# One decoder layer with a mixture of MLP and KAN experts: attention set up in one block each, KAN chunks, first KAN loads and last KAN round in another order

## The chip, the cores and the metric

The kernel runs on one core of a Trainium2 chip. The metric is the device time of one execution in microseconds. The kernel before took 2317.84, 2323.81 and 2324.31 us in three runs, median 2323.81.

The engines are named as in the profile: PE is TensorE (matmul), DVE is VectorE, ACT is ScalarE, POOL is GpSimd, SP is SyncE, which issues most of the DMAs.

## The reference

The input x is 2048 rows (4 batches of 512) of 256 values. Cut to what matters:

```python
x = x + self_attention(layernorm(x), ln_scale, ln_bias, w_qkv, w_proj, b_proj)     # 16 heads of 16; norms once more inside
x = x + cross_attention(layernorm(x), ctx, mask, Wq, bq, Wk, bk, Wv, bv, Wo, bo)   # keys and values from ctx
h = layernorm(x)
w = top_2_of_8(softmax(h @ gate_W))
mlp_e = gelu(h @ mlp_W1[e] + b1) @ mlp_W2[e] + b2                # 4 experts, 256 -> 1024 -> 256
kan_e = basis(norm(basis(norm(h)) @ W0[e] + b0)) @ W1[e] + b1    # 4 experts, basis: 1 - tanh((v - grid) / 2) ** 2 on 8 grid points
x = x + sum over e of w[e] * expert_e(h)
```

## The kernel before, in words

Everything is float32 in accuracy: an operand is split into a high part (fp32r) and a low part (the rest), and a product is three matmuls: high by high, high by low, low by high. "Casting" a weight makes its high part, `low_part` and the POOL subtractions make low parts.

**Attention** (`attention`, L82) is called twice, for self and for cross attention. Each call has two blocks; a block ends when all engines are through. The first (from L262 on) loads weights, makes their high parts (ACT, L362) and low parts (POOL, L377), norms the first batch (DVE) and prepares the constant rows: KT holds 96 rows of keys and 32 marker rows for each head, which POOL sets to one (L372) and DVE multiplies by a selection (L336). For cross attention PE transposes the weights there (L300, L307) and ACT copies them out. V and `max_cols` are cleared by POOL too. Both calls allocate KT, V and `max_cols` anew.

The second block does the work. Each engine has a `prepare()` (the prologue, a written list of items) and a `step(b, g)` for each batch b and each of four groups g of heads. Items are named by kind: T transposes the source (PE), read by ACT (L710, L712), low part by POOL (L458); K and Q are the projections (L553); KD and QD spread them over the heads (L568); V are the values (L561); M puts the maxima into rows of QT (L578, L728); MT transposes the mask. `scores` (L608) run two ahead of the `maximum` of DVE (self L834, cross L831 with the mask's bias added). A step has eight units u, each with transposed scores (L620), exponentials on ACT (L739) and the weighted values (L633). In self attention the norms of the 12 tiles behind the first batch stand in one piece in DVE's `prepare()` (`norms_of(…, range(TT, NT), …)`). In cross attention POOL converts the four mask tiles (L468, `convert_mask`) behind the second K's low part and ahead of the second Q's.

**KAN weights** are split into high and low parts in DRAM, in 32 chunks per expert, by `KanSplit`: SP loads a raw chunk (L1309), POOL makes high and low (`cut`, L1340, L1343), SP stores both (L1316). Two high/low rooms and four raw rooms exist. Chunks 0 to 15 of each expert are cut during self attention, in units 1, 2, 3 and 7 of each step; 16 to 31 in the MLP.

**MLP** (`mlp_experts`, L1346): 16 turns, four experts by four batches. In the first four turns POOL also makes the low part of the router's input for the batch (`router.low_part`, L1040), which PE waits for at the start of the turn. POOL's order there: `split_weights(0)` (L1431, L1433), `low_part` of batches 1, 2 and 3, all 16 cuts, `split_weights(1)`. SP's order: raw chunks (`split.begin`), MLP weights (L1391, L1395), stores of the chunks (`split.move`).

**KAN** (`kan_experts`, L1640): 19 groups of 256 routed rows. For a group: take its rows (`taken`, SP L1713), transpose (L1826), affine (L1898), basis of 2 x 8 functions (ACT L1784/L1787, DVE L1886/L1889), first layer (U0 = 4 units), `layer_norm` (L1927 to L1935), transposes (L1837), `h1_affine` (L1908), basis, second layer (U1 = 8 units), output (L1956), scatter by POOL (L1762). Both layers' matmuls have line L1815. In the loop `first_layer(turn)` runs beside the second layer of the turn before, so PE always has one of the two. Three rooms (`ROOMS`) hold basis units. The last group's norm, its token, affine and basis stand behind the output of the group before.

Of the kernel before, what the change touches and what calls it, by code (L numbers as in the profile page):

```python
# [7 lines left out]
F32 = mybir.dt.float32  # L8
# [57 lines left out]
def attention(nc, cross, X, psum, const, dram, load_constants=None, prepare_constants=None, store=None):  # L66
# [87 lines left out]
    with ExitStack() as ctx:  # L154
# [19 lines left out]
        KT = sb("KT", [P, H, S], F32R)  # L174
        QT = sb("QT", [P, HP, S], F32R)
        V = sb("V", [P, TT, H, PAD])
        V_next = Z
        neg_max = sb("neg_max", [P, 2, TT, 4])
        max_cols = sb("max_cols", [P, TT, P], F32R)
# [6 lines left out]
        weights_in, small_in, wo_cleared, wo_placed = (sem(n) for n in ("weights_in", "small_in", "wo_cleared", "wo_placed"))  # L186
        w_full, w_high, w_low, w_transposed = (sem(n) for n in ("w_full", "w_high", "w_low", "w_transposed"))
        x_rest_in = sem("x_rest_in")
        prep, cleared, x_in, wo_in, const_in = sem("prep"), sem("cleared"), sem("x_in"), sem("wo_in"), const["in"]
        new_stats = sem("new_stats")  # L190
        stats_steps = []
# [21 lines left out]
        w_all = room[:, 0:KC * 3 * D].rearrange("p (c e) -> p c e", c=KC)  # L213
        wo_pad = room[:, 1536:2560].rearrange("p (g e) -> p g e", g=HG)
        wo_cols = room[:, 2560:3584].rearrange("p (c h d) -> p c h d", c=KC, h=H)
        if cross:
            w_nat = [mask[:, i, :].bitcast(F32).rearrange("p (c d) -> p c d", c=KC) for i in range(4)]
# [39 lines left out]
        weights = [wq, wk, wv, (wo_h, wo_l)]  # L257
        if cross:
            wide = [w_all[:, :, i * D:(i + 1) * D] for i in range(3)] + [wo_pad]
        else:  # L260
            wide = [w_all.rearrange("p c (e w) -> p c e w", w=3)[:, :, :, i] for i in range(3)] + [wo_pad]
        with nc.Block() as block:  # L262
            @block.sync
            def _(sp):
                def load(dst, src, loaded):
                    with nc.allow_non_contiguous_dma(reason="the biases and gains, once"):
                        sp.dma_start(dst, src).then_inc(loaded, 16)

                if cross:
                    load(CTX[:], dram["ctx"].rearrange("(b t p) d -> b p t d", b=B, p=P)[0], ctx_in)  # L270
                    for i, name in enumerate(("Wq", "Wk", "Wv", "Wo")):
                        load(w_nat[i], dram[name].rearrange("(c p) d -> p c d", p=P), weights_in)
                    for i, name in enumerate(("bk", "bq")):
                        load(bias_kq[:, :, i], dram[name].rearrange("(c p) -> p c", p=P), small_in)
                    load(bias_v[:], dram["bv"].partition_broadcast(P), small_in)
                    load(bias_out[:], dram["bo"].partition_broadcast(P), small_in)
                else:
                    x_rows = dram["x"].rearrange("(t p) d -> p t d", p=P)
                    load(X[:, 0:TT, :], x_rows[:, 0:TT, :], x_in)
                    load(w_all, dram["w_qkv"].rearrange("(c p) e -> p c e", p=P), weights_in)  # L280
                    sp.wait_ge(wo_cleared, 1)
                    rows = dram["w_proj"].rearrange("(g j d) e -> j d g e", g=HG, j=4)
                    for j in range(4):
                        load(wo_pad[PAD * j:PAD * j + HD], rows[j], wo_in)
                    for i, name in enumerate(("ln_scale", "ln_bias")):
                        load(ln_affine[:, i, :], dram[name].rearrange("(c p) -> p c", p=P), small_in)
                    load(bias_out[:], dram["b_proj"].partition_broadcast(P), small_in)
                    load_constants(sp)
                    load(X[:, TT:NT, :], x_rows[:, TT:NT, :], x_rest_in)
                sp.wait_ge(small_in, 16 * (4 if cross else 3))  # L290

            @block.tensor
            def _(pe):
                if not cross:
                    return
                pe.wait_ge(weights_in, 16 * 4)
                for i in range(3):
                    for c in range(KC):
                        for e in range(KC):
                            ins = pe.transpose(psum[:, i, (c * KC + e) * P:(c * KC + e + 1) * P],  # L300
                                               w_nat[i][:, e, c * P:(c + 1) * P], const["ident"])
                    ins.then_inc(w_transposed, 1)
                pe.wait_ge(wo_placed, 1)
                for g in range(HG):
                    for e in range(KC):
                        n = g * KC + e
                        ins = pe.transpose(psum[:, 4 + n // 4, (n % 4) * P:(n % 4 + 1) * P],  # L307
                                           wo_cols[:, e, 4 * g:4 * g + 4, :].rearrange("p h d -> p (h d)"),
                                           const["ident"])
                ins.then_inc(w_transposed, 1)  # L310

            @block.vector
            def _(dve):
                if not cross:
                    dve.memset(wo_pad, 0.0).then_inc(wo_cleared, 1)
                    dve.wait_ge(x_in, 16)
                settled = Count(dve, stats_step)
                if cross:
                    statistics(dve, settled, 0, range(NT))
                else:  # L320
                    norms_of(dve, settled, range(TT), X1)
                for t in range(TT):
                    ins = applied(dve, LN - 1, Z[:, t, :], X[:, t, :] if cross else X1[:, t, :], 0, t)
                    ins.then_inc(z_ready, 1) if t == TT - 1 else settled.link(ins)
                settled.settle()
                stats_steps.append(settled.n)
                if cross:
                    dve.wait_ge(small_in, 16 * 4)
                    dve.tensor_scalar(bias_kq[:, :, 1], bias_kq[:, :, 1], SCORE_SCALE, None, ALU.mult).then_inc(prep, 1)

                dve.wait_ge(cleared, 1)
                if not cross:
                    dve.wait_ge(const_in, 16 * 3)
                for j in range(4):
                    rows = KT[96:P, :, :].rearrange("p (g j) s -> p g j s", j=4)[:, :, j, :]
                    dve.tensor_scalar(rows, rows.bitcast(F32), const["select_max"][96:P, j:j + 1], None,  # L336
                                      ALU.mult).then_inc(prep, 1)
                dve.wait_ge(prep, 4 + cross)
                dve.wait_ge(z_ready, 1)

            @block.scalar
            def _(act):
                if cross:

# [10 lines left out]
                for i, ((hi, _), one) in enumerate(zip(weights, wide)):  # L355
# [4 lines left out]
                    elif i == 3:  # L360
                        act.wait_ge(wo_in, 64)
# [1743 lines left out]
```

## Time and profile before

| what | value |
|---|---|
| three runs | 2317.84, 2323.81, 2324.31 us |
| the profiled execution's own time | 2321.04 us |
| its span in the profile | 2319.2 us |
| mean granted PE clock | 0.956 |
| PE busy | 2069.6 us, 89% |
| DVE / ACT / POOL busy | 63% / 49% / 29% |
| self attention, cross attention, MLP, KAN begin at | 0, 440, 927, 1376 us |

The profile lists for each instruction its start and duration and, in square brackets, the idle time of its engine before it and what ended that. The sequence of an engine is fixed by the program, so such a bracket at PE names what PE had to wait for. The granted clock is the share of PE's full speed that the chip let it run at.

### The profile page before, as it was taken

How to read it: one execution, taken by the hardware profiler on the slowest of the kernel's cores; microseconds unless marked ns; L12 is line 12 of the kernel's file. 1: busy time of each engine (PE TensorE's matmuls, PEld its weight loads, DVE VectorE, ACT ScalarE, POOL GpSimd, SP SyncE). 2: the span in 40 equal slices, each digit the busy share in tenths (PEclk: the TensorE clock that was granted, in tenths of full speed). 3: DMA queues.
4: the chain of work that ended last, by engine and by line, in shares of the span. 5: the costliest groups of instructions: out<-in, count | busy, mean ns of one | idle time of the engine just before them, and what ended most of it. 6: DMA issues, size and time to landing. Idle time of an engine off the chain costs nothing. (4 is left out here: it accounts for less than half of the span.)

```text
span 2319.2 us, 38451 instructions
## 1 busy us (share of the span) xinstructions
PE 2069.6 (89%) x12304; PEld 1624.0 (70%) x12304; DVE 1461.6 (63%) x2948; ACT 1126.5 (49%) x1608; POOL 678.5 (29%) x660
## 2 busy tenths in 40 slices
PE   2898989579999997786999978899999999999995
PEld 1555555345555554675888867798889888988895
DVE  8665666545565654476666644667676767676774
ACT  2675666346565653321222223555465546554652
POOL 3465554533131310407787710000000010001001
PEclk9999999779999998798999989999999999999997
DMA  3343434210000000806547549999899999998962
GB/s 95 108 140 120 163 109 164 82 46 23 7 27 1 0 1 22 247 0 213 169 155 223 162 159 424 384 377 373 345 388 380 375 351 383 384 376 348 386 258 65
DMA packets 161501, 465.76 MB, mean 201 GB/s; under 512 B 23875, under 2 KB 95810, under 8 KB 132112
## 3 DMA queue, kind: packets, MB, share of 16 engines
q1 hardware_dynamic: 154416, 457.69, 52.5%
q0 software_dynamic: 7008, 7.18, 1.7%
q8 instruction: 32, 0.52, 0.1%
q14 instruction: 45, 0.37, 0.1%
HBM read 379.39 MB, written 87.56 MB: 201 GB/s over the span
## 5 line engine op out<-in xcount | busy, mean ns | idle before, releaser
L1815 PE MATMUL psum<-k_w,k_basis_h 128*128 128x256 f32 (+1 forms) x3648 | 814.0, 320 | 35.0 <-DVE k_basis_l L1889 35.0
L1815 PEld LDWEIGHTS psum<-k_w,k_basis_h 128*128 128x128 f32 x3648 | 599.5, 189 | 94.8 <-DVE k_basis_l L1889 17.3
L1815 PE MATMUL psum<-k_w,k_basis_l 128*128 128x256 f32 (+1 forms) x1824 | 580.5, 318 | 0.0
L1815 PEld LDWEIGHTS psum<-k_w,k_basis_l 128*128 128x128 f32 x1824 | 344.9, 189 | 28.2
L1784 ACT ACTIVATE k_square<-k_a,marks 128x1024 f32<-128x1024 f32 x152 | 173.8, 1144 | 384.8 <-DVE k_a L1908 300.8
L1762 POOL DMA_INDIRECT out<-k_Y,k_token x38 | 67.0, 1764 | 905.9 <-DVE k_Y L1956 813.9
L1889 DVE SCALAR_TENSOR_TENSOR k_basis_l<-k_square,k_basis_h 128x1024 fp32r<-128x1024 f32 x228 | 279.4, 1225 | 7.8
L831 DVE CUSTOM_DVE_ANT_0 psum<-psum,x_mask_bias 128x512 f32<-128x512 f32 x256 | 176.1, 703 | 144.7 <-PE psum L608 112.2
L1787 ACT ACTIVATE k_square<-k_square 128x1024 f32<-128x1024 f32 x228 | 242.1, 1062 | 7.3
L1522 ACT ACTIVATE m_hidden<-psum,m_b 128x512 f32<-128x512 f32 x128 | 88.2, 689 | 294.7 <-PE psum L1464 279.9
L834 DVE TENSOR_REDUCE s_neg_max<-psum 128x1 f32<-128x512 f32 x256 | 167.8, 686 | 92.5 <-PE psum L608 92.4
L1886 DVE TENSOR_SCALAR k_basis_h<-k_square 128x1024 fp32r<-128x1024 f32 x228 | 157.5, 691 | 92.5 <-ACT k_square L1787 83.7
L1551 DVE CAST m_hid_h<-m_hidden 128x512 fp32r<-128x512 f32 x128 | 82.0, 641 | 154.1 <-ACT m_hidden L1522 151.9
L1343 POOL TENSOR_TENSOR c_low<-c_raw,c_high 128x512 fp32r<-128x512 f32 x128 | 168.8, 1319 | 24.3 <-POOL c_high L1340 22.2
L739 ACT ACTIVATE x_probsT<-psum 128x512 f32<-128x512 f32 x256 | 143.0, 598 | 63.3 <-PE psum L623 60.7
L739 ACT ACTIVATE s_probsT<-psum 128x512 f32<-128x512 f32 x256 | 140.7, 599 | 50.2 <-PE psum L620 49.0
L1476 PE MATMUL psum<-m_w_h,m_hid_h 128*128 128x256 f32 x512 | 147.5, 288 | 6.3 <-DVE X L1561 4.3
L1476 PE MATMUL psum<-m_w_h,m_hid_l 128*128 128x256 f32 x512 | 145.8, 285 | 0.0
L1476 PE MATMUL psum<-m_w_l,m_hid_h 128*128 128x256 f32 x512 | 145.7, 285 | 0.0
L608 PE MATMUL psum<-x_KT,x_QT 128*128 128x512 f32 x256 | 121.2, 492 | 22.7 <-DVE x_neg_max L831 18.6
L1464 PE MATMUL psum<-hT_h,m_w_h 128*128 (+1 forms) x256 | 106.2, 415 | 27.0 <-POOL m_w_l L1433 15.1
L608 PE MATMUL psum<-s_KT,s_QT 128*128 128x512 f32 x256 | 111.3, 451 | 18.7 <-DVE s_neg_max L834 13.2
(319 smaller groups left out, 3679.2 us busy)
## 6 DMA issues: line engine op xcount, KB each, us to landing
k_w<-w_split SPq DMA_DIRECT2D x76, 2048.0 KB, 9.6
k_w<-w_split SPq DMA_DIRECT2D x152, 1024.0 KB, 8.4
c_raw<-in_kan_sl_W SPq DMA_DIRECT2D x128, 256.0 KB, 4.0
w_split<-c_high SPq DMA_DIRECT2D x128, 256.0 KB, 2.5
w_split<-c_low SPq DMA_DIRECT2D x128, 256.0 KB, 3.1
listed<-d_blank SPq DMA_DIRECT2D x1, 8712.0 KB, 32.9
k_taken<-listed SPq DMA_DIRECT2D x20, 264.0 KB, 2.8
x_mask<-in_mask SPq DMA_DIRECT2D x4, 1024.0 KB, 5.2
```

Source lines behind the costliest of these rows:

```text
L608: pe.matmul(psum[:, S_BANK + s % 2, :], QT[:, h // 2, t * P:(t + 1) * P], KT[:, h, :], start=True, stop=True).then_inc(scores_ready, 1)
L739: act.activation(probsT[:, t % 2, 2 * (u % 2) + i, :], psum[:, C_BANK + c % 3, :], ACT.Exp).then_inc(probs_ready, 1)
L831: ins = dve.tensor_tensor_reduce(out=bank, in0=bank, in1=mask_bias[:, s // 4, :], scale=-1.0, scalar=3e38, op0=ALU.add, op1=ALU.min, accum ...
L834: ins = dve.tensor_reduce(out, bank, AX_X, ALU.max, negate=True)
L1343: pool.tensor_tensor(low, raw, high.bitcast(F32), ALU.subtract).then_inc(self.low_ready, 1)
L1464: ins = pe.matmul(psum[:, f % UP_BANKS, :], lhsT, rhs, start=(i == 0), stop=(i == len(terms) - 1))
L1476: ins = pe.matmul(out, hid[:, f % 4, at], w[:, f, :],  start=(f == 0 and i == 0 and t % 2 == 0), stop=(f == FC - 1 and i == 2), skip_group ...
L1784: ins = act.activation(s, a1[:], ACT.Tanh, bias=const["grid"][:, u:u + 1])
L1787: act.activation(s, s, ACT.Square).then_inc(square_ready, 1)
L1815: ins = pe.matmul(o, x[:, r, q, at], w[:, part, q, :], start=(first and q == 0 and i == 0 and opens), stop=(last and q == 3 and i == 2), s ...
L1886: dve.tensor_scalar(basis_h[:, r], s, -1.0, None, ALU.add).then_inc(basis_high, 1)
L1889: dve.scalar_tensor_tensor(low, wide, 1.0, high.bitcast(F32), ALU.subtract, ALU.subtract).then_inc(basis_ready, 1)
```

## The change

- Attention: one block for each call instead of two; what was in the first is now at the head of each engine's `prepare()`. KT, V and `max_cols` are allocated once and used by both calls, so cross attention clears and marks nothing. In self attention ACT writes KT's marker rows (four broadcast copies of 32x2048). The host lays the weights out (`attention_weights`), so that cross attention's transposes and copies are gone. Low parts of the weights are spread over POOL's prologue (0 and 1 first, 2 and 3 behind the Q items), and PE waits on them. Cross attention's mask is loaded ahead of the biases; two of its tiles are converted behind the last T of ctx and two behind Q.
- Self attention: `norms_of` for tiles 4 to 7 in `prepare()`, for tiles 8 to 11 in unit 2 of `step(0, 0)` and for tiles 12 to 15 in its unit 4, each ahead of the unit's maxima.
- MLP: four cuts ahead of each `low_part`, the last four behind them.
- `FirstGroup`: the rows of the first KAN group and two units of its first-layer weights are loaded at the end of the MLP, into rooms that the MLP's raw weights and raw chunks have left.
- Last KAN round: it is unrolled. The last group's `layer_norm` stands in DVE's basis loop of the second layer of the group before (u == 2), its transposes ahead of that layer's last unit, its affine ahead of the output, and the passing of tokens at u == 4 of the last loop.

```diff
-        with nc.Block() as block:
...
+        def load(sp):
...
+            one(w_all, dram["x_qkv" if cross else "s_qkv"], weights_in)
+            if cross:
+                one(mask[:], dram["mask"].rearrange("b (t p) s -> b p t s", p=P)[0], mask_in)
...
+                one(wo_pad, dram["x_out"], wo_in)
...
+        def high_weights(act):
+            for i, ((hi, _), one) in enumerate(zip(weights, wide)):
+                if i in (0, 3):
+                    act.wait_ge(wo_in if i else weights_in, 16)
+                act.copy(hi[:], one).then_inc(w_high, 1)
...
+                for j in range(4):
+                    rows = KT[96:P, :, :].rearrange("p (g j) s -> p g j s", j=4)[:, :, j, :]
+                    act.copy(rows, const["select_max"][96:P, j:j + 1].unsqueeze(2).to_broadcast([32, HG, S])
+                             ).then_inc(marked, 1)
...
-                        norms_of(dve, Count(dve, stats_step, stats_steps[0]), range(TT, NT), scratch)
+                        norms_of(dve, settled_stats, range(TT, 2 * TT), scratch)
...
+                        if not cross and first and u in (2, 4):
+                            norms_of(dve, settled_stats, range((u // 2 + 1) * TT, (u // 2 + 2) * TT), scratch)
...
                 for b in range(1, B):
+                    for n in range((b - 1) * split.each // B, b * split.each // B):
+                        split.cut(pool, 0, n)
                     router.low_part(pool, b)
-                for n in range(split.each):
+                for n in range((B - 1) * split.each // B, split.each):
                     split.cut(pool, 0, n)
...
+                sp.wait_ge(dispatch.sent, 2 * 16 * NT)
+                first.fetch(sp, table, store)
...
+                first_layer(TURNS - 1)
+                second_layer(TURNS - 2, ahead=False, between=TURNS - 1)
                 second_layer(TURNS - 1, ahead=False)
...
+                        if u == 2 and last:
+                            layer_norm(turn)
...
+                body(TURNS - 1, last=True)
+                h1_affine(TURNS - 1, expert(TURNS - 1))
                 output(TURNS - 2)
-                layer_norm(TURNS - 1)
-                pass_on(TURNS - 1, last=True)
-                h1_affine(TURNS - 1, expert(TURNS - 1))
```

## Rows read from the trace of the kernel before

**Rows 1.** The page: busy time by engine, and one of the costliest groups.
```profile
PE 2069.6 (89%) x12304; PEld 1624.0 (70%) x12304; DVE 1461.6 (63%) x2948; ACT 1126.5 (49%) x1608; POOL 678.5 (29%) x660
...
L1343 POOL TENSOR_TENSOR c_low<-c_raw,c_high 128x512 fp32r<-128x512 f32 x128 | 168.8, 1319 | 24.3 <-POOL c_high L1340 22.2
```
**Rows 2.** Timeline (start us, us, engine, line, operation, count [idle before]), start of self attention.
```profile
25.77 4.89 DVE L336 TENSOR_SCALAR s_KT<-s_KT,marks 32x2048 fp32r<-32x2048 f32 x4
...
32.34 0.78 ACT L712 ACTIVATE s_full<-psum,s_ln_affine 128x512 f32<-128x512 f32 x1 [21.78 <-PE psum L545]
```
**Rows 3.** Timeline, from the first scores to the end of step 0.
```profile
55.83 0.79 PE L608 MATMUL psum<-s_KT,s_QT 128*128 128x512 f32 x1 [5.71 <-DVE s_neg_max L834]
...
70.40 1.00 ACT L728 CAST s_QT<-psum 32x1024 fp32r<-32x1024 f32 x1 [2.76 <-PE psum L578]
...
71.45 0.50 PE L608 MATMUL psum<-s_KT,s_QT 128*128 128x512 f32 x1 [1.09 <-ACT s_QT L728]
...
87.66 0.49 PE L608 MATMUL psum<-s_KT,s_QT 128*128 128x512 f32 x1
```
**Rows 4.** Timeline of DVE, the norms of the first four tiles.
```profile
4.53 1.41 DVE L244 BATCH_NORM_STATS2 s_stats<-X 128x6 f32<-128x256 f32 x4 [2.62 <-DMA X<-in_x]
...
20.95 0.38 DVE L235 BATCH_NORM_AGGREGATE s_moments<-s_stats 128x2 f32<-128x6 f32 x4
...
24.36 1.38 DVE L229 TENSOR_SCALAR s_Z<-s_X,s_moments,s_inverse 128x256 f32<-128x256 f32 x4
```
**Rows 5.** Timeline of DVE beside POOL's cuts in the MLP, first and last of 15.
```profile
1066.02 0.17 DVE L56 TENSOR_SCALAR r_work<-r_moments 128x4 f32<-128x4 f32 x1
...
1070.72 1.25 DVE L63 TENSOR_TENSOR r_inverse<-r_inverse,r_work 128x4 f32<-128x4 f32 x1
```
**Rows 6.** Timeline, start of cross attention.
```profile
465.79 0.60 ACT L710 ACTIVATE x_full<-psum 128x512 f32<-128x512 f32 x1 [10.71 <-PE psum L545]
...
483.47 7.95 POOL L468 TENSOR_SCALAR x_mask_bias<-x_mask 128x512 bf16<-128x512 int32 x4
...
486.49 0.80 PE L608 MATMUL psum<-x_KT,x_QT 128*128 128x512 f32 x1 [5.30 <-DVE x_neg_max L831]
...
510.78 0.50 PE L608 MATMUL psum<-x_KT,x_QT 128*128 128x512 f32 x1 [1.09 <-ACT x_QT L728]
```
**Rows 7.** Windows (stretch, its us, busy us by engine, granted clock), cross attention.
```profile
482.00:511.00 29.00, 20.65 (x73) 14.73 (x74) 14.86 (x40) 6.01 (x10) 13.98 (x11) 0.65 0.11 37
511.00:527.00 16.00, 14.79 (x67) 7.15 (x66) 12.06 (x34) 9.97 (x18) 0.00 (x0) 1.00 0.01 2
```
**Rows 8.** Timeline, MLP: a weight load, the starts of turns 1 and 4.
```profile
967.99 3.27 SPq L1395 DMA_DIRECT2D m_raw<-in_mlp_W  x1
...
973.17 0.49 PE L1464 MATMUL psum<-hT_h,m_w_h 128*128 x1 [1.91 <-POOL hT_l L1040]
...
1091.67 0.79 PE L1464 MATMUL psum<-hT_h,m_w_h 128*128 128x512 f32 x1 [15.13 <-POOL m_w_l L1433]
```
**Rows 9.** DMA view, 955 to 1062: issues, KB each, median us to landing.
```profile
c_raw<-in_kan_sl_W SPq DMA_DIRECT2D x10, 256.0 KB, 4.5
...
m_raw<-in_mlp_W SPq DMA_DIRECT2D x1, 1024.0 KB, 9.0
```
**Rows 10.** Timeline, from the MLP to the first KAN group.
```profile
1373.94 1.66 DVE L1561 SCALAR_TENSOR_TENSOR X<-psum,share,X 128x256 f32<-128x256 f32 x4 [2.21 <-PE psum L1476]
...
1380.81 1.12 PE L1826 MATMUL psum<-ident,k_taken 128*128 128x128 f32 x4 [6.99 <-DMA k_taken<-listed]
```
**Rows 11.** Timeline, the last KAN group.
```profile
2265.87 0.87 DVE L1956 TENSOR_SCALAR k_Y<-psum,k_share 128x256 f32<-128x256 f32 x2 [4.27 <-PE psum L1815]
...
2276.06 0.17 DVE L1945 CAST k_token<-k_meta 128x2 uint32<-128x2 f32 x1 [3.63 <-DMA out<-k_Y,k_token]
...
2277.21 1.90 DVE L1908 TENSOR_SCALAR k_a<-psum,k_affine 128x256 f32<-128x256 f32 x4 [0.91 <-DVE k_share L1946]
...
2283.51 0.76 PE L1815 MATMUL psum<-k_w,k_basis_h 128*128 128x256 f32 x2 [9.06 <-DVE k_basis_l L1889]
```

More of the change, by code:

```diff
@@ L254, in norms_of @@
             statistics(dve, settled, 1, tiles)
[L257 to L261, printed above, removed]
-        with nc.Block() as block:
[L263 to L329, printed above, removed]
-                dve.wait_ge(cleared, 1)
-                if not cross:
-                    dve.wait_ge(const_in, 16 * 3)
@@ new lines, in low_weights, with clear @@
+        def low_weights(pool, i):
+            (hi, lo), one = weights[i], wide[i]
+            pool.wait_ge(w_high, i + 1)
+            pool.tensor_tensor(lo[:], one, hi[:].bitcast(F32), ALU.subtract).then_inc(w_low, 1)
+        def clear(pool):
+            for n, (at, value) in enumerate(((max_cols[:].bitcast(F32), 0.0), (V[:], 0.0),
+                                             (V[:, :, :, HD:HD + 1], 1.0))):
+                pool.memset(at, value).then_inc(cleared, 1)
+                pool.wait_ge(cleared, n + 1)
@@ L642, in prepare @@
                             pe.wait_ge(const["ready"], 3)
+                            if not cross:
+                                pe.wait_ge(marked, 4)
                         item_products(item, 0, (0, i))
@@ L1277, with __init__ @@
     RAW = 4
-    def __init__(self, nc, ctx, name, const, dram, store, first, each, signals, done=0):
+    def __init__(self, nc, ctx, name, const, dram, store, first, each, signals, done=0, rooms=None):
         def sb(what, depth, dt=F32):
@@ L1284, in __init__ @@
         self.const, self.dram, self.store, self.first, self.each = const, dram, store, first, each
-        self.raw, self.high, self.low = sb("raw", self.RAW), sb("high", 2, F32R), sb("low", 2, F32R)
+        if rooms is None:
+            self.raw, self.high, self.low = sb("raw", self.RAW), sb("high", 2, F32R), sb("low", 2, F32R)
+        else:
+            self.raw, (self.high, self.low) = rooms.split_raw, rooms.split_parts
         self.raw_in, self.kept, self.high_ready, self.low_ready = signals
@@ L1679, in sem @@
             return ctx.enter_context(nc.semaphore(f"k_{name}"))
-        w0, w1 = sb("w0", [P, U0, 2, 4, F2], F32R), sb("w1", [P, U1, 2, 4, D], F32R)
-        taken = sb("taken", [P, GT, ROW])
+        w0_rest, w1 = sb("w0", [P, U0 - first.AHEAD, 2, 4, F2], F32R), sb("w1", [P, U1, 2, 4, D], F32R)
+        w0 = [first.weights[u][:] if u < first.AHEAD else w0_rest[:, u - first.AHEAD] for u in range(U0)]
+        taken = first.taken
         a0, a1 = sb("a0", [P, KC, GS]), sb("a1", [P, C2, GS])
@@ L1736, in body @@
                         fetch1(turn - 1, u, e)
-                take(0)
                 e = entry(1, 0, 0, E - 1)
-                for u in range(U0):
+                for u in range(first.AHEAD, U0):
                     fetch0(0, u, e)
@@ L1859, in second_layer @@
                             h0_transposes(turn + 2)
+                        if u == U1 - 2 and between is not None:
+                            h1_transposes(between)
                 h0_transposes(0)
@@ L1957, in output, with body @@
                                           ALU.mult).then_inc(y_ready, 1)
-                def body(turn, second=False):
+                def body(turn, second=False, last=False):
                     for u in range(U0):
```

221 lines of the change are left out of this document (141 added, 80 removed).

## The prediction, made before the changed kernel was timed

> **What bounds the kernel now.** I read the page's busy shares first. TensorE is busy for 2069.6 of the 2319.2 us [rows 1], so the work of TensorE itself is the bound, and a change that doesn't shorten that work can only take from the 249.6 us in which it stands still. Then I listed TensorE's gaps on the timeline, longest first, and looked at what ended each. They fall into five places, and the change has one edit for each: the start of self attention [rows 2, 3], the start of cross attention [rows 6, 7], the turns of the MLP [rows 8], the step from MLP to KAN [rows 10], and the last KAN round [rows 11]. In each place I asked which wait ends last; only the stretch from there to the next full queue of TensorE is worth anything.
>
> **Self attention, start.** Now TensorE's first useful result is read by ACT at 32.34, because a block of its own has to end first, and its last work is four marker multiplies into s_KT on VectorE, 4.89 us from 25.77 [rows 2]. The change takes that block border away and gives the marks to ACT. VectorE then needs, for the first four tiles, statistics 1.41, aggregation and 15 small operations 3.41 (20.95 to 24.36), the application 1.38, the same again for the second norm and a last application 1.38 [rows 4]: 1.41 + 3.41 + 1.38 + 1.41 + 3.41 + 1.38 = 12.4 us from 4.53, so 16.9; some POOL work beside it costs some 2.5, so the source is ready at about 19.5. ACT casts the weights and writes four marks of 32x2048 before it reads. The nearest row is ACT's 32x1024 copy with 1.00 us [rows 3]; VectorE's mark took 4.89/4 = 1.22. Four marks lie between 4.9 and 8.0; I take 7.4, close to twice the ACT row. With the last cast at about 13.5, ACT is free at about 21: the first read moves from 32.34 to 21.1, that is -11.2 [rows 2].
>
> The second stall here is 5.71 us at 55.83, where TensorE waits for the first maxima because VectorE was busy with the norms of twelve tiles [rows 3]. After the change VectorE has four tiles to norm there, 1.41 + 3.41 + 1.38 + 1.41 + 3.41 = 11.0 us [rows 4], which end at about 36; first scores come at about 38. The stall goes: step 0 starts at 71.45 - 11.2 - 5.7 = about 54.
>
> But the other eight tiles go into step 0, in two batches at u=2 and u=4 ahead of that unit's maxima. Step 0 takes 87.66 - 71.45 = 16.2 us now and VectorE has little slack in it. Queued behind each batch are the maxima, and TensorE can run only two scores ahead of these, so each batch of 11.0 us is almost all a stall. POOL cuts KAN chunks at that time. Beside such cuts 15 small operations took 5.95 us (1066.02 to 1071.97), not 3.0 [rows 5]; the first batch has two such chains, so about +6. Stalls: 11.0 + 6 + 11.0 = 28. Step 0 ends at 54 + 16.2 + 28 = 98 instead of 87.66. **Self: +10** (if half of each batch hides and no cut is in the way: -3; all chains slowed: +13; I keep +3 to +13, as the two-score lead speaks against hiding).
>
> In [rows 5] a single one of these operations, 0.17 us otherwise, took 1.25 us beside a cut. The Trainium skill, "SBUF — State Buffer", section "SBUF: two separate sides", says that VectorE and GpSimd share a port pair which one of them holds for a whole instruction; the row agrees. The rule speaks against norms set beside cuts: were VectorE held for the whole of seven cuts of 1.9 us in and behind step 0, that would be some 13 us, an estimate, where the rows give +6; the sum would then be 7 higher.
>
> **Cross attention, start.** Now the weights are transposed on TensorE and copied by ACT, cross attention's own KT is cleared by POOL and marked by VectorE; ACT reads the first transpose at 465.79 [rows 6]. After the change the weights come in ready, KT, V and the columns are those of self attention, and nothing is cleared. ACT waits for the last weight, x_out, and casts: x_out is the last of eight loads, issued at about 443 behind the 1 MB mask, and a 1 MB load took 9.0 us [rows 9], so it lands at about 452 and the first read is at about 453: -12.8. Two of the mask conversions move ahead of the Q part on POOL. The four took 7.95 us [rows 6], two cost 3.9 there: that leaves -8.9 at the Q products. But the 5.30 us stall at 486.49, for maxima that wait for the mask, goes with them: -8.9 - 5.3 = -14.2, less 0.4 for two conversions still behind, -13.8 at the third score. From there to 510.78 are 24.3 us at a granted clock of 0.65; the next stretch shows 1.00 [rows 7]. If the clock stays low that stretch keeps its length; if it is up early it shrinks towards 17.5 (the same stretch of self attention, 55.83 to 71.45, is 15.6 [rows 3], and the mask's transposes add some 1.9). -13.8 to -20.6; I take the middle. **Cross: -17** (-12 to -21).
>
> **MLP.** Now POOL does 16 cuts in one piece after the last low part, and split_weights for the second expert comes behind them: TensorE waits 15.13 us at 1091.67 [rows 8]. Interleaved four by four, split_weights follows low_part(3) and four cuts; the gap goes: -15.1. Its price: cuts 0 to 3 now stand ahead of low_part(1), which turn 1 waits for at 973.17. Their raw tiles are issued just ahead of the m_raw load at 967.99 [rows 8]; at 4.5 us each [rows 9] they land near 970, and cuts 2 and 3 need the parts of 0 and 1 stored first. Those stores are issued behind that 1 MB load, which takes 9.0 us to land [rows 9], and are through near 978.5; two more cuts, each a c_high and a c_low of 1.32 us [rows 1], end at about 983.4; low_part 2.4: turn 1 starts at 986 instead of 973.2: +12.8 (+9 to +15). Turns 2 and 3 have more than 30 us of idle POOL ahead of their low parts and pay nothing. **MLP: -2** (-6 to +3).
>
> The wait on the 9.0 us load is a row [rows 9]. The Trainium skill, "DMA: Bandwidth & Descriptors", section "Queues, rings and completion order", says that descriptors of one queue start in order on a DMA engine; by that rule the two stores start only behind m_raw, as I took it. Were they not, turn 1 would start 2 us earlier and the sum would be -27.
>
> **First KAN loads.** Now the last X add ends at 1375.6 and the first group's transposes start at 1380.81, behind a load that is issued late, a gap of 6.99 [rows 10]. SP has nothing else to do by then (its last chunk is stored some 30 us earlier). The transposes need only the X adds' block to end: about 1376.6 to 1377. The first products wait for the basis chain, which shifts along. **-4** (-3 to -4.5).
>
> **Last KAN round.** Now the layer norm of the last group, the scatter's token (waited for until 2276.06), the affine and the basis stand one after the other between 2265.87 and 2283.51 [rows 11]. After the change the norm is inside the basis loop of the round before, at u=2, and its transposes ahead of the last unit; the affine stands ahead of the output, and the token is taken later. What is left behind the transposes is 2277.21 to 2283.51 = 6.3 us [rows 11], of which the last unit covers 2.8. The norm delays the bases behind it: 5.8 us (2266.66 to 2272.42), of which the three rooms of basis hide about half, 2.9; the transposes add 0.9. Layer 2 of the last but one ends at 2265.8 + 3.8 = 2269.6 less what a gap had before it, near 2268.7; the last one starts at 2268.7 - 2.8 + 6.3 = 2272.2: -11.3. The dropped look-ahead is worth some 0.7. **-12** (-10 to -13).
>
> **Sum** against the profiled execution's own 2321.04 us (span 2319.2): +10 - 17 - 2 - 4 - 12 = -25, so **2296**. The median of the runs shown, 2323.81, is 2.8 higher, so 2299 is the same forecast by it. About 0.3%, 7 us, can be told from no change.
>
> **Rivals.** (a) The first four cuts fit into POOL's idle time, turn 1 waits for nothing: another -12.8, 2283. For it: POOL idles ahead of turn 1; against it: the stores behind m_raw. (b) Low parts come late in turns 1, 2 and 3: 2 x 12.8 more, 2321, no change; against it: over 30 us of idle POOL each. (c) The batches in step 0 hide: -28 there, with a half hidden -15, so 2268 to 2281. Against it: maxima stand behind them. (d) Slower: the granted clock. Behind the stalls of cross attention's start it stood at 0.65 over 482 to 511 [rows 7], where work took 24.3 us that I put at 17.5 at full clock: 28% of the stretch is lost. Two stalls of 11 to 17 us in step 0 could bring this about in self attention. It eats the whole 25 us when it lasts for 25/0.28 = 90 us; up to self attention's end, some 330 us, it costs 92, so 2321 to 2388. Against it: in cross attention it was back at 1.00 by 511 as the steps' dense products began [rows 7], and step 0 resumes with such products. (e) The early loads don't come early: +4, 2300, inside the forecast.
>
> **Chances.** Forecast 0.64; (a) 0.13; (b) 0.07; (c) 0.11; (d) 0.05. The forecast's own range is 2286 to 2307. With a part of (a) and (c) the range that I give is **2281 to 2310**, by the bounds above and a part of the rivals on each side; about 2 in 10 lie outside. Faster by over 0.3% (under 2314): 0.87; within: 0.08; slower: 0.05.
>
> **What would show it.** Self: first ACT read near 21, no stall ahead of the third score, then two stalls of 11 to 17 us in step 0, each ended by VectorE's maxima; if (c), these are short. Cross: first ACT read near 453, third score near 472. MLP: no gap at turn 4 and a new one of about 13 us at turn 1 ended by POOL's hT_l; if (a) it is missing. KAN: taken is loaded before 1376 of the old time; the gap of 9.06 at the end is down to some 3.5. The forecast is wrong above all if the batches in step 0 are not stalls, or if the clock in the windows after them stays near 0.65.

## The result, and the profile after

The changed kernel takes 2315.95 us (median of 20 runs, 2311.29 to 2322.61), the kernel before 2322.35 beside it: a ratio of 0.9979, 95% interval 0.9972 to 0.9987. The forecast was 2296, with a range of 2281 to 2310 and a chance of 0.87 for a gain of over 0.3%. The change gains 6.4 us, less than that bound (7 us); some 19 of the 25 us that were forecast are missing.

The profiled execution of the changed kernel took 2322.61 us (span 2320.8), the slowest of the 20, so its total can't be set against the median. Its stages are set against those of the trace before, one by one, and beside them stand those of a second trace of the same program, which took 2317.66 us (the first of the experiments). Four rows of the kernel before that were not needed until now: the last projection of self attention, the first product of the router (start of the MLP), and the scatters of the second and the seventeenth KAN group (timeline: start us, us, engine, line, operation [idle before]).

```profile
429.69 0.55 PE L598 MATMUL psum<-s_wo_h,s_OT_h 128*128 128x256 f32 x1 [3.03 <-POOL s_OT_l L479]
...
927.27 1.09 PE L990 MATMUL psum<-ident,r_Hn 128*128 128x128 f32 x4 [8.60 <-DVE r_Hn L1069]
...
1524.73 1.56 POOL L1762 DMA_INDIRECT out<-k_Y,k_token  x1 [43.84 <-DVE k_Y L1956]
...
2221.23 1.55 POOL L1762 DMA_INDIRECT out<-k_Y,k_token  x1 [37.67 <-DVE k_Y L1956]
```

The timeline of the changed kernel: these places, and those of [rows 2, 3, 6, 8, 10, 11].

```profile
21.39 0.78 ACT L680 ACTIVATE s_full<-psum,s_ln_affine 128x512 f32<-128x512 f32 x1
...
39.88 0.50 PE L571 MATMUL psum<-KT,s_QT 128*128 128x512 f32 x1 [0.62 <-DVE s_neg_max L804]
...
54.29 0.47 PE L571 MATMUL psum<-KT,s_QT 128*128 128x512 f32 x1 [1.14 <-ACT s_QT L696]
...
77.06 1.39 PE L571 MATMUL psum<-KT,s_QT 128*128 128x512 f32 x2 [16.73 <-DVE s_neg_max L804]
...
95.40 0.79 PE L571 MATMUL psum<-KT,s_QT 128*128 128x512 f32 x1 [11.44 <-DVE s_neg_max L804]
...
103.10 0.50 PE L571 MATMUL psum<-KT,s_QT 128*128 128x512 f32 x1
...
447.24 0.55 PE L561 MATMUL psum<-s_wo_h,s_OT_h 128*128 128x256 f32 x1 [3.03 <-POOL s_OT_l L426]
...
469.81 0.59 ACT L678 ACTIVATE x_full<-psum 128x512 f32<-128x512 f32 x1
...
493.47 0.50 PE L571 MATMUL psum<-KT,x_QT 128*128 128x512 f32 x1 [0.76 <-DVE x_neg_max L801]
...
514.64 0.47 PE L571 MATMUL psum<-KT,x_QT 128*128 128x512 f32 x1 [1.14 <-ACT x_QT L696]
...
928.19 1.09 PE L995 MATMUL psum<-ident,r_Hn 128*128 128x128 f32 x4 [8.60 <-DVE r_Hn L1074]
...
940.73 0.80 PE L1482 MATMUL psum<-hT_h,m_w_h 128*128 128x512 f32 x1 [10.60 <-POOL hT_l L1045]
...
969.67 1.56 PE L995 MATMUL psum<-ident,r_Hn 128*128 128x128 f32 x8 [2.15 <-DVE r_Hn L1074]
...
977.08 0.43 SPq L1327 DMA_DIRECT2D w_split<-c_high  x1
...
983.97 0.62 POOL L1351 TENSOR_SCALAR c_high<-c_raw 128x512 fp32r<-128x512 f32 x1 [5.47 <-issue]
...
990.60 0.79 PE L1482 MATMUL psum<-hT_h,m_w_h 128*128 x1 [15.46 <-POOL hT_l L1045]
...
1376.79 1.66 DVE L1579 SCALAR_TENSOR_TENSOR X<-psum,share,X 128x256 f32<-128x256 f32 x4 [2.57 <-PE psum L1494]
...
1379.29 0.72 PE L1845 MATMUL psum<-ident,first_taken 128*128 128x128 f32 x4 [2.98 <-PEq L1392]
...
1523.94 1.56 POOL L1781 DMA_INDIRECT out<-k_Y,k_token  x1 [45.18 <-DVE k_Y L1978]
...
2231.35 1.55 POOL L1781 DMA_INDIRECT out<-k_Y,k_token  x1 [39.75 <-DVE k_Y L1978]
...
2284.40 0.77 PE L1834 MATMUL psum<-k_w,k_basis_h 128*128 128x256 f32 x2 [3.63 <-DVE k_basis_l L1911]
```

Read as differences from the trace before, these rows give a balance of the whole span; the last two columns hold the borders and differences of the second trace.

| stretch | border before | border after | gained or lost | forecast | border, second trace | gained or lost |
|---|---|---|---|---|---|---|
| self attention, to the end of step 0 | 87.66 | 103.10 | +15.4 | +10 | 102.11 | +14.4 |
| rest of self attention | 429.69 | 447.24 | +2.1 | 0 | 444.98 | +0.8 |
| cross attention | 927.27 | 928.19 | -16.6 | -17 | 926.92 | -15.6 |
| MLP, to the last X add | 1373.94 | 1376.79 | +1.9 | -2 | 1373.66 | +0.1 |
| first KAN loads, to the transposes | 1380.81 | 1379.29 | -4.4 | -4 | 1376.16 | -4.4 |
| KAN, to the scatter of group 17 | 2221.23 | 2231.35 | +11.6 | no term | 2227.73 | +11.1 |
| last round, to the end | 2319.2 | 2320.8 | -8.5 | -12 | 2315.8 | -9.9 |

The five places that the forecast costed sum up to -12.2 in the first trace and -15.3 in the second, and not to -25. The rest of self attention adds 2.1 and 0.8, and the rounds between, which the forecast left out of the sum, lose 11.6 and 11.1. In these rounds almost nothing waits, and the granted clock is 1.00 from 1530 to 2220 in both kernels: fifteen of them take (2221.23 - 1524.73) / 15 = 46.43 us before and (2231.35 - 1523.94) / 15 = 47.16 after. The page has TensorE busier, not idler:

```profile
PE 2082.9 (90%) x12243; PEld 1637.1 (71%) x12280; DVE 1439.6 (62%) x2997; ACT 1129.7 (49%) x1606; POOL 666.3 (29%) x654
```

That is 13.3 us more than in [rows 1], of which step 0 of self attention has 4.7 (below). The groups of TensorE between 1600 and 2100 us, shapes apart (busy us, mean ns of one | idle time before), show which products are longer in the rounds: those of the second layer, 128x256. First the kernel before, then the changed one.

```profile
L1815 PE MATMUL psum<-k_w,k_basis_h 128*128 128x256 f32 x1364 | 239.3, 280 | 4.2 <-DVE k_basis_l L1889 4.2
L1815 PE MATMUL psum<-k_w,k_basis_h 128*128 128x512 f32 x694 | 218.9, 396 | 0.0
L1815 PE MATMUL psum<-k_w,k_basis_l 128*128 128x256 f32 x683 | 189.8, 278 | 0.0
```

```profile
L1834 PE MATMUL psum<-k_w,k_basis_h 128*128 128x256 f32 x1366 | 249.9, 285 | 3.1 <-DVE k_basis_l L1911 3.0
L1834 PE MATMUL psum<-k_w,k_basis_l 128*128 128x256 f32 x684 | 193.4, 283 | 0.0
L1834 PE MATMUL psum<-first_w,k_basis_h 128*128 128x512 f32 x352 | 110.5, 394 | 0.0
L1834 PE MATMUL psum<-k_w,k_basis_h 128*128 128x512 f32 x320 | 99.7, 392 | 0.0
```

A product of 256 columns lasts 285 ns in place of 280, one of 512 columns 392 or, with the two units of `FirstGroup` (first_w), 394 in place of 396. From start to start, worked out from the starts in these traces, second-layer products are 113 to 118 ns apart before and 120 after. With 192 of them in a round this makes up the 0.7 us.

### The profile page after: what moved, and what is told of

It is laid out like the page before. It is cut to its first block and busy times, and to the rows that moved or that the text cites. A ratio compares the mean times of both kernels' runs of the same rounds, so it can differ in the third digit from the quotient of the medians.

```text
span 2320.8 us, 38328 instructions
## 1 busy us (share of the span) xinstructions
PE 2082.9 (90%) x12243; PEld 1637.1 (71%) x12280; DVE 1439.6 (62%) x2997; ACT 1129.7 (49%) x1606; POOL 666.3 (29%) x654
## 5 line engine op out<-in xcount | busy, mean ns | idle before, releaser
L1834 PE MATMUL psum<-k_w,k_basis_h 128*128 128x256 f32 (+1 forms) x3040 | 638.5, 308 | 16.8 <-DVE k_basis_l L1911 16.7
L1834 PEld LDWEIGHTS psum<-k_w,k_basis_h 128*128 128x128 f32 x3040 | 495.0, 192 | 49.8 <-DVE k_basis_l L1911 19.1
L1834 PE MATMUL psum<-k_w,k_basis_l 128*128 128x256 f32 (+1 forms) x1520 | 464.6, 306 | 0.0
L1834 PEld LDWEIGHTS psum<-k_w,k_basis_l 128*128 128x128 f32 x1520 | 292.0, 192 | 12.2
L1834 PE MATMUL psum<-first_w,k_basis_h 128*128 128x512 f32 x608 | 193.5, 399 | 13.1 <-DVE k_basis_l L1911 13.1
L571 PE MATMUL psum<-KT,s_QT 128*128 128x512 f32 x256 | 112.8, 458 | 41.2 <-DVE s_neg_max L804 35.9
L1834 PEld LDWEIGHTS psum<-first_w,k_basis_h 128*128 128x128 f32 x608 | 114.1, 190 | 40.4 <-issue 13.6
```

Source lines behind the costliest of these rows:

```text
L571: pe.matmul(psum[:, S_BANK + s % 2, :], QT[:, h // 2, t * P:(t + 1) * P], KT[:, h, :], start=True, stop=True).then_inc(scores_ready, 1)
L1834: ins = pe.matmul(o, x[:, r, q, at], w[:, part, q, :], start=(first and q == 0 and i == 0 and opens), stop=(last and q == 3 and i == 2), s ...
```

## The experiments

**The four theories first tried.** Is the slow pace that of the program or of one execution; what do the norms in step 0 cost; what do the cuts ahead of the low parts cost; is the unrolled last round to blame?

*The changed kernel once more.* No edit.

> The changed kernel once more, unchanged, for a second profile. The first profile of it shows the KAN rounds at 47.2 us each where the kernel before has 46.4, which is about 12 us over the loop and eats the gain of the last round. Theory A, the slower pace belongs to the changed program: rounds at 47.0 to 47.3 us again, in every execution, time 2312 to 2320. Theory B, the pace is a matter of the single execution (the profiled one was the slowest of twenty, 2322.6 against a median of 2316.0): rounds at 46.2 to 46.7, and a time 5 to 10 us under 2322.

2318.13 us over 12 runs, ratio 0.9978 (0.9967 to 0.9990); the fifteen rounds, from scatter to scatter as above here and in all runs below, are at 47.19 us. The pace belongs to the program: theory A.

*Norms back in the prologue.*

```diff
-                        norms_of(dve, settled_stats, range(TT, 2 * TT), scratch)
+                        norms_of(dve, settled_stats, range(TT, NT), scratch)
...
-                        if not cross and first and u in (2, 4):
-                            norms_of(dve, settled_stats, range((u // 2 + 1) * TT, (u // 2 + 2) * TT), scratch)
```

> The changed kernel, with the norms of tiles 8 to 15 taken out of step 0 of self attention and put back with those of tiles 4 to 7 at the head of VectorE's prologue. Theory A, the two batches cost what the trace shows (two stalls of 16.7 and 11.4 us, and some 5 us of half clock behind them) and their cover in the prologue is what the kernel before had (a stall of about 5 us ahead of the third score): 16.7 + 11.4 + 5 - 5 = 28 us less, about 2288. Rival: VectorE is short of time through the first batch anyway, and its work moves the stall without removing it: less than 10 us of gain, above 2306.

2287.15 us, 0.9839 (0.9825 to 0.9852): 31 us less than the changed kernel beside it. Its timeline has the stall ahead of the third score again, 6.18 in place of the 5.71 of [rows 3], and none in step 0.

```profile
45.31 0.80 PE L571 MATMUL psum<-KT,s_QT 128*128 128x512 f32 x1 [6.18 <-DVE s_neg_max L804]
...
61.94 0.47 PE L571 MATMUL psum<-KT,s_QT 128*128 128x512 f32 x1 [1.14 <-ACT s_QT L696]
...
78.45 0.50 PE L571 MATMUL psum<-KT,s_QT 128*128 128x512 f32 x1
```

Not all of the 31 us are the price of the two batches. Step 0 begins at 61.94 and ends at 78.45; in the second trace of the changed kernel it begins at 53.66 and ends at 102.11. So the two batches cost the step 31.9 us, the twelve norms under the prologue's products 8.3, and self attention gains the difference, 23.7 (expected: 28). Another 11.2 us are gained in cross attention, whose code is the same. There the same products are busy for 7.0 us less, at a higher granted clock (windows from the last projection of self attention to the router; the second trace of the changed kernel, then this run):

```profile
444.98:926.92 481.94, 424.31 (x2251) 252.85 (x2289) 255.76 (x732) 258.74 (x452) 122.83 (x104) 0.93 0.06 19
```

```profile
421.58:892.29 470.71, 417.29 (x2252) 249.59 (x2289) 255.82 (x732) 258.87 (x452) 122.94 (x104) 0.95 0.06 20
```

Every run below that has this edit gains 9 to 12 us there; why the clock falls less stays open. Some 4 us are lost again in the KAN stage, where this run's rounds take 47.42.

*Low parts ahead of the cuts.*

```diff
                 for b in range(1, B):
-                    for n in range((b - 1) * split.each // B, b * split.each // B):
-                        split.cut(pool, 0, n)
                     router.low_part(pool, b)
-                for n in range((B - 1) * split.each // B, split.each):
-                    split.cut(pool, 0, n)
+                    if b < B - 1:
+                        for n in range((b - 1) * split.each // 2, b * split.each // 2):
+                            split.cut(pool, 0, n)
```

> The changed kernel, with the MLP's first 16 cuts in another order: low part of batch 1, eight cuts, low part of batch 2, eight cuts, low part of batch 3, then the weights of expert 1. Theory A, the 15.5 us gap at turn 1 comes from the cuts that stand ahead of its low part, and the gap of 15.1 us at turn 4 in the kernel before came from the cuts behind the last low part: both are gone, 13 us less, about 2303. Rival: the loads and stores of the chunks then hold up a later low part or the weights of expert 1, and the gap appears at turn 2, 3 or 4: between 2312 and 2320.

2310.49 us, 0.9949 (0.9931 to 0.9968), 7.6 us less than the changed kernel: between the two theories. The gap at turn 1 is down to 1.91, and turn 4 has none; but a smaller one is now found where VectorE works on the router's shares beside the cuts.

```profile
969.39 0.50 PE L1481 MATMUL psum<-hT_h,m_w_h 128*128 x1 [1.91 <-POOL hT_l L1045]
...
1030.84 1.01 PE L1009 MATMUL psum<-ident,r_shares 128*8 128x128 f32 x4 [3.85 <-DVE r_shares L1126]
```

The rest of the 13 us has not been traced row by row.

*The last round as before.* PE and DVE loops to TURNS, `take(TURNS)` on SP and the old tail:

```diff
-                with pe.Fori(2, TURNS - 1) as turn:
+                with pe.Fori(2, TURNS) as turn:
                     first_layer(turn)
                     second_layer(turn - 1)
-                first_layer(TURNS - 1)
-                second_layer(TURNS - 2, ahead=False, between=TURNS - 1)
+                h1_transposes(TURNS - 1)
                 second_layer(TURNS - 1, ahead=False)
```

> The changed kernel with the last KAN round as it was before (the loops run to the last group, norm, token, affine and basis of it stand one after the other). Theory A, the last round's order saves 9 to 11 us by itself and nothing else hangs on it: 2325 to 2327, rounds at 47.2 us as in the changed kernel. Theory B, the unrolled last round has slowed the loop (another loop body on TensorE): rounds return to 46.4 us, 16 x 0.8 = 12 us come back and the time is 2312 to 2316, no change.

2327.83 us, 1.0018 (1.0010 to 1.0027), rounds at 47.23: 9.7 us slower than the changed kernel. The new last round gains 9.7 us, and it is not what slows the others.

**Then the place in memory.** What was left of the change in the KAN stage is `FirstGroup`. It puts the taken rows, 2112 bytes of a partition, ahead of the weights: from `k_w0` (units 2 and 3) and `k_w1` on, the weights lie 2112 bytes higher, the basis where it was. The distance from second-layer weights to basis was 64 bytes beyond a multiple of 512, and is now such a multiple. Four runs, on both edits above.

*Both edits.*

> The changed kernel with both edits, the norms of tiles 8 to 15 back in the prologue and the low parts ahead of the cuts. Theory A, the two places don't touch each other and their gains add: 31 us of the first and 7.6 of the second from 2318, 2280, with the KAN rounds still at 47.2 us. Rival: with self attention shorter, the later transfers fall differently and a part is given back: above 2285.

2278.45 us, 0.9828 (0.9803 to 0.9852), rounds at 47.35. Against 2318.13 that is 39.7 less, or some 35 by the ratios to the kernel before beside each (0.9828 and 0.9978). The two gains, 31.0 + 7.6 = 38.6, add up as far as the intervals tell.

*Weights and basis where they were, modulo 512.*

```diff
         self.taken = ctx.enter_context(nc.sbuf_tensor("first_taken", [P, GT, ROW], F32))
+        ctx.enter_context(nc.sbuf_tensor("first_pad1", [P, 112], F32))
...
+        sb("pad2", [P, 16])
         a0, a1 = sb("a0", [P, KC, GS]), sb("a1", [P, C2, GS])
```

> The kernel of both edits with padding between the tiles of the KAN stage. In the kernel before, the first- and second-layer weights lie at 416 modulo 512 bytes of a partition and the basis at 480; the tile of taken rows now stands ahead of them (2112 bytes), so that the rest of the first layer's weights and all of the second's lie at 480, the basis where it was. Here weights are at 416 and the basis at 480 again, 512 bytes higher. Theory P, the place of the weights in memory sets the pace of the second layer's products (113 to 118 ns each before, 120 after): rounds at 46.4 us, 12 us less than both edits alone, about 2268. Rival O, it is the order or number of instructions (another loop body, weights in three tiles): rounds stay at 47.2, no difference to both edits alone.

2262.46 us, 0.9770 (0.9734 to 0.9806), rounds at 46.47.

*All at 0 modulo 512* (24 and 112 words of padding around `FirstGroup`'s tiles, none ahead of `a0`).

> The kernel of both edits with weights and basis all at 0 modulo 512 bytes. Theory P in the form that a weight tile that doesn't begin on a line of memory costs extra: the pace is best here, 113 ns or less for a product of 256 columns, rounds at 46 us or less, under 2268. In the form that only the distance between weights and basis counts: distance 0 as in the changed kernel, rounds at 47.2. Rival O: 47.2.

2278.42 us, 0.9816 (0.9796 to 0.9835), rounds at 47.18: not the place of the weights, the distance.

*Only the distance*: just `sb("pad2", [P, 16])` ahead of `a0`.

> The kernel of both edits with 64 bytes of padding ahead of the tiles behind the weights: weights stay at 480 modulo 512, the basis moves to 32, so its distance from the weights is that of the kernel before (64). Theory P by distance: rounds at 46.4. Theory P by the weights' own place: rounds stay at 47.2. Rival O: 47.2.

2264.91 us, 0.9761 (0.9742 to 0.9780), rounds at 46.47. Theory O falls, and so does the weights' own place; the distance sets the pace.

**Undone and done by itself.** The same 64 bytes in the changed kernel, and a distance of 0 in the kernel before (there the padding is `[P, 112]`).

```diff
+        sb("pad2", [P, 16])
         a0, a1 = sb("a0", [P, KC, GS]), sb("a1", [P, C2, GS])
```

> The changed kernel itself, with nothing but 64 bytes of padding ahead of the tiles behind the KAN weights. Theory P, the distance of 0 (modulo 128 bytes) between second-layer weights and basis, which the change has brought about by putting the taken rows ahead of the weights, costs some 12 us of the gain: rounds at 46.4 to 46.5 us, about 2305 to 2306, a ratio of 0.993 to the kernel before. Rival: the padding only helps together with the two edits of the runs before it: 2316 to 2318, rounds at 47.2.

> The kernel before with 448 bytes of padding ahead of the tiles behind its KAN weights, so that both weights and basis lie at 416 modulo 512, a distance of 0 modulo 128 as in the changed kernel. Theory P: its rounds go from 46.4 to 47.2 us, products of 256 columns at 120 ns, and the time is some 12 us longer, 2332 to 2335. Rival, the pace hangs on what else the change did: 46.4 and 2322.

The changed kernel with 64 bytes of padding: 2303.71 us, 0.9930 (0.9916 to 0.9944), 12.2 less than the changed kernel's first median and 14.4 less than its second; by the ratios (0.9930 against 0.9979 and 0.9978) some 11. The kernel before at distance 0: 2332.49, 1.0056 (1.0042 to 1.0069), 12.5 slower than beside it (2320.00). The groups of products (view as above) change over: first the padded changed kernel, then the kernel before at distance 0.

```profile
L1835 PE MATMUL psum<-k_w,k_basis_h 128*128 128x256 f32 x1354 | 236.4, 279 | 4.1 <-DVE k_basis_l L1912 4.0
L1835 PE MATMUL psum<-k_w,k_basis_l 128*128 128x256 f32 x677 | 187.9, 278 | 0.0
L1835 PE MATMUL psum<-k_w,k_basis_h 128*128 128x512 f32 x352 | 111.7, 399 | 0.0
```

```profile
L1816 PE MATMUL psum<-k_w,k_basis_h 128*128 128x256 f32 x1360 | 249.1, 285 | 4.4 <-DVE k_basis_l L1890 4.2
L1816 PE MATMUL psum<-k_w,k_basis_h 128*128 128x512 f32 x678 | 210.1, 391 | 0.0
L1816 PE MATMUL psum<-k_w,k_basis_l 128*128 128x256 f32 x681 | 192.7, 283 | 0.0
```

The 256-column products follow the distance, not the kernel: 279 or 280 ns at 64, 285 at 0. Those of 512 columns go the other way, 394 to 399 at 64 and 390 to 392 at 0.

**Other distances.** *Each layer at its better one*, first-layer weights at 0 and second-layer weights at 64:

> Both edits, with the second layer's weights at a distance of 64 bytes from the basis (products of 256 columns at 113 to 118 ns in the runs so far) and all of the first layer's at a distance of 0 (products of 512 columns at 227 instead of 233). If the pace hangs on the weights and the basis of each product alone: 96 products less 6 ns, 0.3 to 0.6 us per round under f1, rounds at 45.9 to 46.2, 2253 to 2259. Rival: the 227 comes from what a unit inherits of the one before it, and is not seen here: 2262.

2263.09 us, 0.9756 (0.9741 to 0.9771), rounds at 46.42. The 512-column products are at 390 to 393 ns as wanted, but the round doesn't get shorter: no gain over the 2262.46 us and 46.47 of the run with the places of before, as the rival had it. *32, 128 and 192 bytes* (`pad2` of 8, 32 and 48 words):

> Both edits with 32 bytes of padding, a distance of 32 between weights and basis. Theory P with a step of 64: bytes 32 apart fall into the same piece as at a distance of 0 for half of the rows, rounds between 46.5 and 47.2 or at 47.2. Theory P with a step of 32: as good as 64, rounds at 46.4, about 2263.

> Both edits with 128 bytes of padding ahead of the tiles behind the KAN weights: the basis lies 128 bytes beyond a multiple of 512 from the weights. A period of 128: as slow as at distance 0, rounds at 47.2 us, some 2276 to 2279. A period of 512 (only a distance of 0 is bad): rounds at 46.4 to 46.5, 2262 to 2266.

> Both edits with 192 bytes of padding, a distance of 64 modulo 128. A period of 128: as fast as at 64, rounds at 46.4 to 46.5 us, 2262 to 2266. If 64 itself counts and not the distance modulo 128: 47.2 and 2276 to 2279.

| distance | us | ratio (interval) | round |
|---|---|---|---|
| 0 (both edits) | 2278.45 | 0.9828 (0.9803 to 0.9852) | 47.35 |
| 32 | 2275.52 | 0.9808 (0.9793 to 0.9823) | 47.07 |
| 64 | 2264.91 | 0.9761 (0.9742 to 0.9780) | 46.47 |
| 128 | 2271.99 | 0.9796 (0.9759 to 0.9833) | 47.15 |
| 192 | 2269.78 | 0.9772 (0.9740 to 0.9803) | 46.69 |

128 is as slow as 0 by its rounds, and 192 lies near 64, but not at it. A period of 128 explains most of it and not all; the rule stays open. What in the memory or in TensorE makes the pace was not tried either. The padding also moves every tile behind the basis, so that it is the basis and no other of these tiles is argued, from TensorE's reading nothing but weights and basis in these products, and not shown by a run of its own.

## Why the prediction was wrong

**The missing term.** The forecast took it that only the first and the last KAN round change, because only these are edited, and left the seventeen between out of the sum. The step that failed is that one. `FirstGroup` moved the weights in memory, and with them the pace of every product in a stage that is bound by TensorE alone: +11.6 and +11.1 in the traces, 11 to 14 us by the padded kernel. With 64 bytes of padding the changed kernel is at 2303.7, inside the forecast's range, and still 5 to 8 us over its 2299 (by the median) or 2296: the terms that follow make up the rest. The opening of the forecast had what was needed, that a gain or loss in the work of TensorE itself counts in full; the edits were then only searched for waits.

**Self attention, +10.** +15.4 and +14.4, more than the upper bound of +13. The working holds as far as it goes: first read at 21.39 (forecast 21.1), no stall ahead of the third score (0.62), step 0 from 54.29 (54), stalls of 16.73 and 11.44 (17 and 11). What was mis-sized is the work of the step between the stalls, taken as the 16.2 us of [rows 3]: 103.10 - 54.29 - 16.73 - 11.44 = 20.6. The granted clock shows why, in windows (stretch, its us, busy us by engine, clock; step 0 of the kernel before, then the changed kernel). The step has 69 products in both, busy for 14.80 us before and 19.54 after. TensorE stood still, and what it did next ran at the lower of its two levels (1.2 of 2.4 GHz) for a time, 0.79 us for a score at 95.40 and 0.50 at 103.10.

```profile
71.45:87.66 16.21, 14.80 (x69) 7.96 (x69) 11.30 (x18) 11.96 (x22) 12.18 (x15) 1.00 0.69 229
```

```profile
54.29:103.10 48.81, 19.54 (x69) 9.57 (x69) 36.49 (x118) 12.12 (x22) 14.07 (x17) 0.69 0.36 113
56.00:72.00 16.00, 3.72 (x14) 2.28 (x13) 14.85 (x42) 5.50 (x11) 10.68 (x12) 0.80 0.78 247
72.00:98.00 26.00, 9.32 (x24) 4.44 (x24) 19.70 (x74) 2.88 (x6) 1.86 (x2) 0.57 0.19 61
98.00:114.00 16.00, 15.19 (x77) 7.77 (x77) 9.70 (x20) 11.94 (x22) 0.00 (x0) 0.95 0.01 2
```

The forecast had this as rival (d), for a long stretch only; it should have stood in the sum with 4 to 5 us, as the price of these two stalls. As said against (d), the clock was back soon, 0.95 from 98 on. The 2.1 us in the rest of self attention (0.8 in the second trace) were not explained.

**The port.** The first batch lies under POOL's cuts and took from 59.14 to 76.05, 16.9 us, the second lies under none and took 11.5:

```profile
59.14 1.39 DVE L241 BATCH_NORM_STATS2 s_stats<-X 128x6 f32<-128x256 f32 x4
...
63.89 1.23 DVE L61 TENSOR_TENSOR s_work<-s_work 128x4 f32<-128x4 f32 x1
...
75.89 0.16 DVE L63 TENSOR_TENSOR s_inverse<-s_inverse,s_work 128x4 f32<-128x4 f32 x1
...
83.10 1.40 DVE L241 BATCH_NORM_STATS2 s_stats<-X 128x6 f32<-128x256 f32 x4
...
94.46 0.16 DVE L63 TENSOR_TENSOR s_inverse<-s_inverse,s_work 128x4 f32<-128x4 f32 x1
```

```profile
63.84 1.26 POOL L1354 TENSOR_TENSOR c_low<-c_raw,c_high 128x512 fp32r<-128x512 f32 x1 [0.18 <-POOL c_high L1351]
```

That is 5.4 for the cuts, close to the +6 taken from the rows. The Trainium skill's rule of the shared port ("SBUF — State Buffer", section "SBUF: two separate sides") names the mechanism, and the trace agrees with it: a 0.16 us operation takes 1.23 and ends at 65.12, where the cut beside it ends at 65.10. The 13 us that it would allow for were not reached. Only seven of the first batch's rows are longer than in the second, by 5.4 us together. The others fell into POOL's pauses, or lay beside a cut without a delay, as the statistics at 69.83 (1.40 us; 1.41 without a cut).

**Cross attention, -17.** -16.6 and -15.6 in sum. The first read came as worked out (469.81, less 17.6 of delay ahead of it: 452.3, forecast 453). By the borders of the first trace: the third score came 7.0 behind the old one with those 17.6 of delay, so -10.6 where the forecast had -13.8, and the step began at -13.7. The two conversions ahead of the Q part were priced at 3.9; from the first read to the first score it took 7.3 more than before (491.95 - 469.81 = 22.1, and 480.58 - 465.79 = 14.8). The stretch to the step shrank by 3.1 (from 24.3 to 514.64 - 493.47 = 21.2), and 2.9 more were gained behind the step's start, where the forecast had nothing: the sum is close, its terms are not, and the match is luck in part.

**MLP, -2.** +1.9 and +0.1. The two gaps were as forecast: the one at turn 4 is gone, the one at turn 1 is 15.46 where it was 1.91 [rows 8], +13.5 for a forecast of +12.8. The rest of the +1.9 stands ahead of turn 1: the first product waits for 10.60 where it waited for 9.22 (938.43 in the trace before), and the transposes of the second batch for 2.15 where they had no wait. So turn 1 begins 16.5 us later in its stage and not 12.8. The first cut waits for its raw tile until 973.96, where the forecast had the tiles landed near 970; the gap still has the size that was worked out because TensorE came to it later too, and that is luck in part. The 1 MB load of weights, issued at 970.77, lands 11.1 us later, at 981.9; the first two stores are issued behind it, at 977.08 and 977.55, land after 5.5 and 6.2 us, and the cut that waits for them starts at 983.97. That order agrees with the Trainium skill's page "DMA: Bandwidth & Descriptors", section "Queues, rings and completion order"; what the stores would have taken without that load ahead of them no run shows.

**First KAN loads, -4.** -4.4 in both traces. **Last round, -12.** -8.5 and -9.9, and 9.7 in the run that undoes it; the remaining gap is 3.63 (forecast some 3.5). The 2 us that are short of the forecast were not traced; the slower pace is not what takes them, as the same stretch gains 10.1 in the trace of the padded kernel.

**The rivals.** (a) and (c) fell by their rows, 15.46 and 16.73 with 11.44; (b) fell too, as the low part is waited for by under 1 us at turn 2 and by 1.81 at turn 3, and (e) by its -4.4. Rival (d) came true in its mechanism and not in its length. That (c) was worth asking is seen in the run with the norms back in the prologue, where self attention gains 23.7 us.

## What to carry to other kernels

An edit that adds or drops a tile moves all tiles behind it, and in a stage without waits this alone can cost more than an edit elsewhere gains (12 us here, where the last round gained 10): compare the time of one unedited round ahead of anything else, and try a padding of 64 bytes between the operands of the products. A gain of a run is read by stages too: of the 31 us above, 11 came from a stage that the edit doesn't touch. Work that is "only moved" belongs where its engine has nothing in line behind it: twelve norms under the prologue's products cost 8 us, eight of them ahead of a step's maxima 32. The version with both edits and the old places takes 2262.46 us, 0.9770 (0.9734 to 0.9806) of the kernel before, and beats both kernels.

## What the runs showed of the hardware

The pace of TensorE's products depended on the distance in a partition's memory between the weights that it loads and the tiles behind them, by all appearances the operand that it streams. Products of 256 columns with a weight load each started every 113 to 118 ns at a distance of 64 bytes (modulo 512) and every 120 ns at 0, with next to nothing waiting and a granted clock of 1.00; products of 512 columns went the other way by some 5 ns in their length. Over the KAN rounds, each of 192 and 96 such products, that came to 11 to 14 us in the changed kernel and 12.5 us in the kernel before.
